# Routers with the tokens streaming in column groups, and block 0's choice made chunk by chunk

**Profile.** How to read it: one execution, slowest core, us unless ns; L and a number is a source line. 1 busy time by engine, 2 the same in 40 slices (tenths; PEclk the granted TensorE clock), 3 DMA queues, 4 the chain that set the end, 5 groups by cost and what they waited for, 6 DMA issues and landing times.

```text
span 686.4 us, 12626 instructions
## 1 busy us (share of the span) xinstructions
PE 612.2 (89%) x4114; PEld 480.5 (70%) x4114; DVE 401.8 (59%) x972; ACT 319.6 (47%) x698; POOL 204.0 (30%) x228
## 2 busy tenths in 40 slices
PE   4989998999999999998777979997978769999994
PEld 4868887899988888777455646665656547787663
DVE  6376657555545384757684766563534156666577
ACT  2213334566554334433354434543434458888542
POOL 0237540300005450400220003452456505555400
PEclk9999999999999999999989999999899989999998
DMA  9995563643325320351559526646730304554363
GB/s 320 273 62 171 164 209 96 204 119 116 110 70 181 72 62 1 112 138 30 130 158 211 114 80 174 154 154 181 141 70 3 50 18 142 162 159 140 111 213 106
DMA packets 90167, 88.85 MB, mean 129 GB/s; under 512 B 31407, under 2 KB 82690, under 8 KB 88290
## 3 DMA queue, kind: packets, MB, share of 16 engines
q1 hardware_dynamic: 81706, 69.14, 39.9%
q0 software_dynamic: 7888, 18.79, 8.8%
q10 hardware_dynamic: 512, 0.13, 0.1%
HBM read 51.44 MB, written 36.45 MB: 128 GB/s over the span
## 4 chain that ended last, share of the span: by engine, by line
PE 72%; DVE 15%; DMA 5%; issue 3%; ACT 3%; SPq 1%; POOL 0%; ACTq 0%; DVEq 0%; POOLq 0%
PE bank L925 10%; PE bank L1004 9%; PE bank L1036 6%; PE bank L757 5%; PE bank L1085 4%; PE bank L990 3%; PE bank L1142 3%; PE bank L850 3%; PE bank L945 3%; PE bank L1160 3%; PE bank L1117 3%; PE bank L1017 3%; DMA QS<-mT 2%; PE bank L802 2%; PE bank L1144 2%
## 5 line engine op out<-in xcount | busy, mean ns | idle before, releaser
L646 POOL DMA_INDIRECT slots<-xn,slot_of x64 | 66.1, 1032 | 133.8 <-DVE slot_of L1817 61.8
L2038 DVE TENSOR_REDUCE mneg<-bank 128x2 f32<-128x512 f32 (+1 forms) x96 | 62.6, 685 | 50.4 <-PE bank L1119 49.8
L670 POOL DMA_INDIRECT rets<-results,slot_of x32 | 34.2, 1070 | 108.8 <-DMA results<-ys 69.7
L743 POOL DMA_INDIRECT results_by_token<-ys,logits x47 | 45.5, 967 | 51.2 <-ACT ys L1486 49.9
L1942 DVE TENSOR_TENSOR xgl<-bank,xgh 128x256 f16<-128x256 f32 (+1 forms) x86 | 36.4, 424 | 38.5 <-ACT xgh L1463 37.9
L1568 ACT ACTIVATE exps_first_keys<-bank 128x512 f32<-128x512 f32 x64 | 35.2, 597 | 41.5 <-PE bank L1144 41.3
L1914 DVE TENSOR_TENSOR hf<-bank,sg 128x512 f32<-128x512 f32 x36 | 24.8, 688 | 47.4 <-PE bank L925 47.4
L1142 PE MATMUL bank<-QS,KS 101*128 101x256 bf16 (+1 forms) x256 | 37.7, 263 | 15.0 <-DMA QS<-mT 14.6
L1438 ACT ACTIVATE sg<-bank 128x512 f32<-128x512 f32 x36 | 21.5, 598 | 61.2 <-PE bank L925 61.2
L1117 PE MATMUL bank<-KS,QS 99*128 99x256 bf16 (+1 forms) x256 | 38.4, 259 | 10.4 <-DVE mneg L2038 9.4
L1949 DVE TENSOR_TENSOR hs<-bank,gs 128x176 f32<-128x176 f32 x86 | 29.3, 341 | 26.9 <-ACT gs L1469 23.7
(11 more groups left out here) (236 smaller groups left out, 1633.9 us busy)
## 6 DMA issues: line engine op xcount, KB each, us to landing
xn<-slots SPq DMA_DIRECT2D x86, 128.0 KB, 2.2
projection_parts<-parts SPq DMA_DIRECT2D x8, 768.0 KB, 3.9
QS<-projection_parts SPq DMA_DIRECT2D x16, 384.0 KB
KS<-projection_parts SPq DMA_DIRECT2D x16, 384.0 KB
slots<-zrow SPq DMA_DIRECT2D x1, 6016.0 KB, 27.1
results<-ys SPq DMA_DIRECT2D x39, 128.0 KB, 1.7
x<-in_x SPq DMA_DIRECT2D x8, 512.0 KB, 6.2
rets<-results_by_token SPq DMA_DIRECT2D x8, 512.0 KB, 7.0
```

The source lines that it names most:

```text
L646: pool.indirect_dma_start(out=slots_dram, out_offset=bass.IndirectOffsetOnAxis(ap=at, axis=0), in_=xn[:, t, :], in_offset=None).then_inc(s ...
L743: pool.indirect_dma_start(out=returned_dram, out_offset=bass.IndirectOffsetOnAxis(ap=returns_to[:, j:j + 1], axis=0), in_=ys1[:, j % YRING ...
L2038: dve.tensor_reduce(mneg[:, qt, first:first + 2 * heads - 1:2], PS[6 + p % 2][:].rearrange("p (n k) -> p n k", n=heads), AX.X, ALU.max, ne ...
```

**Old kernel.**

| | us |
|---|---|
| runs, median of 3 | 685.59 (684.63 to 689.01) |
| the profiled execution, whole | 689.09 |
| its span, first to last instruction | 686.4 |
| TensorE busy | 612.2 |
| VectorE busy | 401.8 |

**Task.**

```python
# block 0's mixture: 8 experts of 176, 2 chosen, and a gated shared part
logits = x @ router_weight.T
probs = softmax(logits); top_v, top_i = top_k(probs, 2)
top_v = top_v / top_v.sum(-1)
out = sum over the two experts of top_v * expert(x)
out = out + sigmoid(x @ shared_gate_w.T) * shared
# block 1's mixture: 16 experts of 176, 2 chosen
scores = sigmoid(xf @ gate_w.T); topv, topi = top_k(scores, 2)
topv = topv / topv.sum(-1)
```

**Patch.**

`router` now takes as the stationary operand 32 columns of the weights (`GROUP = 32`), the router's 9 or 16 and their neighbours, and streams 128 tokens past them; the four tiles of a chunk write to four column groups of one bank, so the logits come out with the experts on the partitions. ScalarE copies them to SBUF (`logits_copy`, into `lgT`), and one transpose on TensorE (`logits_by_token`) gives them by token: in block 0 to bank 1, 128 columns a chunk, in block 1 to the second part of the router's own bank. VectorE's reads take the first 9 or 16 of each 32.

In block 0 VectorE copies each chunk's logits to SBUF and picks the two best and their places from the logits themselves, chunk by chunk. The softmax over 8 experts is gone: the two best logits less the best go through the exponential (2 values a token), and `shares` divides by their sum. `shared_gate` and `shares` stand behind `own_tiles`. On TensorE chunk c's transpose back stands between the next chunk's transposes and its router, the last one behind `queries(0)`. The third tile of keys and values waits for the chosen experts, as the bank is no longer held by the logits.

In block 1 the transposes back are at the item after the router's (chunks 0 and 1), in `attention(0)` behind the first two score products of sequence 1 (chunk 2), and behind score product 10 (chunk 3), whose router has moved ahead of that product, with product 11 now before `values`. Left out below are renamed semaphores and the parameters that `best_values`, `best_experts` and `shares` lose or gain.

```diff
@@ -93,6 +94,16 @@
 def token(L, n):
...
+def logits(L, c, by_token):
+    return 2 * chunk(L, c) + 1 + by_token
+def routed(L, c):
+    return 5 * L + c + 1
 def once(L, n):
@@ -312,6 +323,8 @@
+        lgT = aT[:, 0, 0:P], zrow[:, 0:P]
         class Routing:
@@ -332,7 +345,7 @@
-        top0 = scratch[0][:, 7 * NTOK * E0:7 * NTOK * E0 + NTOK].rearrange("p (t e) -> p t e", e=1)
+        gate_logits = scratch[0][:, 6 * NTOK * E0:6 * NTOK * E0 + NTOK * G0].rearrange("p (t e) -> p t e", e=G0)
@@ -793,16 +806,21 @@
-                n, base, w = ((G0, 512, a0), (E1, 1024, a1))[L]
-                bank = PS[1 if L == 0 else 6 if c < 2 else TAIL_BANK]
-                for t in range(TPC * c, TPC * c + TPC):
-                    at = t if L == 0 else t % TPC
-                    for k in range(KT):
-                        w0_ = base + k * (KVR, VR)[L] + D
-                        mm = pe.matmul(bank[:, at * n:(at + 1) * n], xt[:, k, t * P:(t + 1) * P],
-                                       w[:, w0_:w0_ + n], start=(at == 0 and k == 0), stop=(k == 1),
-                                       skip_group_check=True)
+                w, base, row = ((a0, 512, KVR), (a1, 1024, VR))[L]
+                bank = PS[0 if L == 0 else 6 if c < 2 else TAIL_BANK]
+                for k in range(KT):
+                    for t in range(TPC):
+                        w0_, tok = base + k * row + D, (TPC * c + t) * P
+                        mm = pe.matmul(bank[t * GROUP:(t + 1) * GROUP, 0:P], w[:, w0_:w0_ + GROUP],
+                                       xt[:, k, tok:tok + P], start=(k == 0), stop=(k == 1), skip_group_check=True)
...
+            def logits_by_token(L, c):
+                pe.wait_ge(router_act, routed(L, c))
+                if L == 0 and c:
+                    pe.wait_ge(rt_vec, 3 * c - 2)
+                out_ = PS[1][:, c * P:(c + 1) * P] if L == 0 else PS[6 if c < 2 else TAIL_BANK][:, P:2 * P]
+                pe.transpose(out_, lgT[L], ident).then_inc(lg_ps, 1)
             def counts(L):
@@ -839,8 +857,7 @@
                 elif t == 2:
-                    pe.wait_ge(lsub_set, 1)
-                    pe.wait_ge(ex_set, 1)
+                    pe.wait_ge(chosen_set, 1)
@@ -1056,14 +1073,13 @@
-            front(0, 1)
-            front(0, 2)
-            router(0, 1)
-            front(0, 3)
-            router(0, 2)
-            router(0, 3)
+            for c in range(1, NCH):
+                front(0, c)
+                logits_by_token(0, c - 1)
+                router(0, c)
...
             queries(0)
+            logits_by_token(0, NCH - 1)
             keys_values(0, 0)
@@ -1199,6 +1215,8 @@
+                if c >= 0 and n == 2:
+                    logits_by_token(1, c)
@@ -1247,6 +1265,8 @@
                     scores(u + 1, 1)
+                if u == 0:
+                    logits_by_token(1, NCH - 2)
@@ -1289,14 +1309,18 @@
                     scores(u + 1, 9)
+                    if u == 0:
+                        router(1, NCH - 1)
                     scores(u + 1, 10)
+                    if u == 0:
+                        logits_by_token(1, NCH - 1)
+                        scores(u + 1, 11)
+                        pe.wait_ge(lg_read, NCH)
...
-                        if u == 0:
-                            router(1, NCH - 1)
-                            pe.wait_ge(lg_read, NCH)
...
-                    scores(u + 1, 11)
+                    if u:
+                        scores(u + 1, 11)
@@ -1355,6 +1379,11 @@
+            def logits_copy(L, c):
+                act.wait_ge(lg_ps, logits(L, c, False))
+                bank = PS[0 if L == 0 else 6 if c < 2 else TAIL_BANK]
+                act.activation(lgT[L], bank[:, 0:P], ACT.Copy).then_inc(router_act, 1)
             def weight_high(n):
@@ -1525,6 +1554,8 @@
             def chunk_before(k):
...
+                if c >= 2 and n == 1:
+                    logits_copy(1, c - 2)
@@ -1542,13 +1573,16 @@
             deviation(1)
             deviation(2)
             x_copies(0, 1)
+            logits_copy(0, 0)
             deviation(3)
             x_copies(0, 2)
+            logits_copy(0, 1)
             x_copies(0, 3)
-            act.wait_ge(lsub_set, 1)
-            act.activation(routes[0].ex, routes[0].lg, ACT.Exp)
-            act.activation(sgate[:], PS[1][:, 0:NTOK * G0].rearrange("p (t e) -> p t e", e=G0)[:, :, E0:G0], ACT.Exp,
-                           scale=-1.0).then_inc(ex_set, 1)
+            logits_copy(0, 2)
+            logits_copy(0, 3)
+            act.wait_ge(below_first, 1)
+            act.activation(sgate[:], gate_logits[:, :, E0:G0], ACT.Exp, scale=-1.0)
+            act.activation(routes[0].ex[:, :, 0:2], routes[0].pr[:, :, 0:2], ACT.Exp).then_inc(router_act, 1)
...
             relu_queries(0)
@@ -1617,6 +1651,7 @@
                 if u == 0:
                     x_copies(1, NCH - 1, (1,))
+                    logits_copy(1, NCH - 1)
@@ -1643,6 +1678,7 @@
             high_part(7, BOUNDARY_BANK[7])
+            logits_copy(1, NCH - 2)
             gate(0, 2 * NCH - 2)
@@ -1736,37 +1772,46 @@
-            def probabilities(step):
-                R = routes[0]
-                dve.wait_ge(lg_ps, NCH)
-                lg = PS[1][:, 0:NTOK * G0].rearrange("p (t e) -> p t e", e=G0)[:, :, 0:E0]
-                step(dve.tensor_reduce(top0[:, :, 0], lg, AX.X, ALU.max))
-                dve.tensor_tensor(R.lg, lg, top0.to_broadcast([P, NTOK, E0]), ALU.subtract).then_inc(lsub_set, 1)
-                dve.wait_ge(ex_set, 1)
-                step(dve.tensor_reduce(topsum[:, :, 0], R.ex, AX.X, ALU.add))
-                step(dve.reciprocal(topsum[:], topsum[:]))
-                step(dve.tensor_tensor(R.pr, R.ex, topsum[:].to_broadcast([P, NTOK, E0]), ALU.mult))
-                step(dve.tensor_scalar(sgate[:], sgate[:], 1.0, None, ALU.add))
-                step(dve.reciprocal(sgate[:], sgate[:]))
             def sigmoids(step):
...
-                dve.wait_ge(ex_set, once(1, 1))
+                dve.wait_ge(router_act, routed(1, NCH))
...
-            def best_values(L, step):
-                R = routes[L]
+            def gate_logits_copy(c, step):
+                dve.wait_ge(lg_ps, logits(0, c, True))
+                src = PS[1][:].rearrange("p (t e) -> p t e", e=GROUP)
+                step(dve.tensor_copy(gate_logits[:, TPC * c:TPC * c + TPC, :], src[:, TPC * c:TPC * c + TPC, 0:G0]))
+            def best_logits(c, step):
+                for t in range(TPC * c, TPC * c + TPC):
+                    ins = dve.max(topk[:, t, :], gate_logits[:, t, 0:E0])
+                step(ins)
+            def best_indices(c, step):
+                for t in range(TPC * c, TPC * c + TPC):
+                    ins = dve.max_index(topki[:, t, :], topk[:, t, :], gate_logits[:, t, 0:E0])
+                step(ins)
+            def below_first_logit():
+                dve.tensor_tensor(routes[0].pr[:, :, 0:2], topk[:, :, 0:2], topk[:, :, 0:1].to_broadcast([P, NTOK, 2]),
+                                  ALU.subtract).then_inc(below_first, 1)
+            def best_values(step):
+                R = routes[1]
...
-            def best_experts(L, tiles, step):
-                R = routes[L]
+            def best_experts(tiles, step):
+                R = routes[1]
@@ -1781,11 +1826,17 @@
-            def shares(step):
-                step(dve.tensor_tensor(topsum[:], topk[:, :, 0:1], topk[:, :, 1:2], ALU.add))
+            def shares(best, step):
+                step(dve.tensor_tensor(topsum[:], best[:, :, 0:1], best[:, :, 1:2], ALU.add))
...
-                step(dve.tensor_tensor(share[:], topk[:, :, 0:2], topsum[:].to_broadcast([P, NTOK, 2]), ALU.mult))
+                step(dve.tensor_tensor(share[:], best[:, :, 0:2], topsum[:].to_broadcast([P, NTOK, 2]), ALU.mult))
+            def shared_gate(step):
+                dve.wait_ge(router_act, routed(0, NCH))
+                step(dve.tensor_scalar(sgate[:], sgate[:], 1.0, None, ALU.add))
+                step(dve.reciprocal(sgate[:], sgate[:]))
             def label_shares():
@@ -1999,9 +2050,9 @@
             def read_logits(c):
-                dve.wait_ge(lg_ps, chunk(1, c + 1))
-                dve.tensor_copy(routes[1].lg[:, TPC * c:TPC * c + TPC, :].rearrange("p t e -> p (t e)"),
-                                PS[6 if c < 2 else TAIL_BANK][:, 0:TPC * E1]).then_inc(lg_read, 1)
+                dve.wait_ge(lg_ps, logits(1, c, True))
+                src = PS[6 if c < 2 else TAIL_BANK][:, P:2 * P].rearrange("p (t e) -> p t e", e=GROUP)
+                dve.tensor_copy(routes[1].lg[:, TPC * c:TPC * c + TPC, :], src[:, :, 0:E1]).then_inc(lg_read, 1)
             def first_shared_parts(n):
@@ -2108,17 +2159,22 @@
+            rstep = Steps(rt_vec, -1)
             for c in range(NCH):
...
+                if c == NCH - 1:
+                    gate_logits_copy(0, rstep)
...
-            rstep = Steps(rt_vec, -1)
-            probabilities(rstep)
-            best_values(0, rstep)
```

(32 more changed lines are left out.)

**Forecast.** TensorE, busy 612 of 686 us, was taken to bound the kernel. First block 3.1 plus second block 3.1 make 6.2 us, off the median 685.59: 679.4 us (chance 0.45), range 675.5 to 684.0.

**Effect.** Run time went down by 0.55%.

| us | before | after |
|---|---|---|
| median of 12 runs each | 688.22 (682.35 to 692.96) | 684.98 (682.18 to 688.77) |
| profiled execution, whole | 689.09 | 685.91 |
| its span | 686.4 | 684.1 |

The ratio of the times is 0.9945, with an interval of [0.9923, 0.9966]: the change gains 3.8 us (2.3 to 5.3). Forecast were 6.2 us and a time of 679.4, at most 684.0; the measured 684.98 lies outside that range. Two things put it there: a smaller gain, and a higher base, as the median of the three runs shown was 685.59 and that of twelve is 688.22.

The account below looks back on a forecast made before the run.

Parts of the forecast that it names:

- What bounds the kernel: Whole kernel: TensorE, busy 612 of 686 us; in the first 50 us also VectorE's choice of experts.
- Routers: Both blocks: a router in four column groups takes 0.55 us at full clock, 1.1 at half.
- groups that do not overlap: Rival, both blocks' routers: 3.6 us each at half clock, so slower by 6.9 us, 692.5; chance 0.06.
- The new turn: First block: transposes, copies, transpose back and router take 4.1 us a chunk; queries start at 25.4, against 29.86.
- The choice, the counts, the moved steps: First block: experts chosen at 33.8, counts at 36.5; moved gate and shares cost 1.2 us, key-value product at 42.6.
- First block: First block's whole term: the first key-value product moves from 45.7 to 42.6, 3.1 us gained.
- The clock rises earlier: Rival, first block: the new routers lift the clock, 2.8 us more, 9.0 in all, 676.6; chance 0.15.
- New waits: Rival, first block: TensorE's two waits of 1.9 us drop the clock, costing 2.7; gain 3.5, 682.1; chance 0.20.
- The second block up to the maxima: Block 1: shorter routers less transposes back gain 1.0 us each in chunks 0 and 1, 1.1 in chunk 3.
- The second block from the maxima to the end: Block 1: chunk 3's gain, between 0 and 1.1 by the maxima's transfer, taken as 1.1; whole block 3.1 us.
- the second block gives nothing: Rival, block 1: VectorE's combining and the maxima's transfer set its times; gain 3.1 to 4, 682; chance 0.14.
- A sign of being wrong: Signs: score products or second queries newly at half rate, routers of 3 us, counts after 38, last transfer unmoved.

Follow-up runs that it names:

- Run 4: The changed kernel with the last transpose back between the two halves of the queries, and gate and shares right behind the marking: 680.79 us, ratio 0.9919.
- block 0 alone: The changed kernel with block 1's router, order and reads put back as before, so only block 0 is changed: 684.55 us, ratio 0.9955.
- number 8: Run 4's kernel with unread products in seven TensorE waits around and in block 1's attention: 670.39 us, ratio 0.975.
- block 0 alone with the fill: The kernel with only block 0 changed, plus unread products in seven TensorE waits around and in block 1's attention: 676.08 us, ratio 0.9808.
- the fill: Unread products in seven TensorE waits around and in block 1's attention; added to the unchanged kernel: 676.60 us, and 680.25 us when repeated.
- early products: number 8 with further unread products in the first stage, around the first chunks' transposes and the first router: 671.84 us, ratio 0.9751.
- block 1 alone: The changed kernel with block 0 put back as before, so only block 1 is changed: 687.2 us, ratio 0.9998.

**Why the prediction was right and wrong.**

**What bounds the kernel.** Right. TensorE's shorter routers and the stretch of VectorE's choice were where the time was.

**Routers: right.** 0.57 us at the full clock for 0.55 forecast, 1.01 at the half for 1.1. The column groups overlap as the weighted values do; with no overlap it would have been 3.6. The rival of groups that do not overlap is false, and whatever changing the tiling costs is inside the 1.01 and 0.57.

**The new turn: right.** 4.25 us for 4.1, queries at 25.78 for 25.4. ScalarE's copy ends TensorE's wait in each turn, 1.23 us in the first and 0.85 in the others.

**The choice, the counts, the moved steps: right.** Counts at 36.26 for 36.5. The gate and the shares take 41.57 - 40.46 = 1.1 us on the way for 1.2, and the key-value product starts at 42.40 for 42.6. Run 4 undoes this step together with the place of the last transpose back, and has the product 1.7 to 2.0 us earlier. First block 3.30 us for 3.1, and block 0 alone gave 3.1 (0.6 to 5.5) in the time. That ScalarE's work on the queries ends only with VectorE's marking was not in my steps; it cost nothing, as the two end together.

**The clock rises earlier: false for the change itself.** Its queries take 5.22 us, so they still begin at the half clock. An earlier rise does happen, though. In number 8's trace, whose front is number 4's, TensorE's timeline reads:

```profile
24.31 0.33 PE L823 MATMUL bank<-cf,aT 128*128 128x128 f32 x1 [0.86 <-ACT aT L1400]
24.57 0.65 PE L814 MATMUL bank<-xt,a 128*32 128x128 f32 x16
```

Here the fourth router is already fast and the counts come 1.9 us earlier, after nothing but transposes and routers. In block 0 alone with the fill the same happens (counts at 34.02). That makes 2 of the 8 traces with the new routers and no early products; with the old routers it is 1 of 5, at 38.52 for 40.7 to 40.8. The size was 1.9 us for the 2.8 I gave; that the new routers are the cause is not shown. I had leaned on the Trainium skill ("TensorE: Matmul & The Clock Gate", Part 4), by which transposes don't count as busy for the clock. The trace of before agreed, this one neither bears the rule out nor refutes it, as routers stand between the transposes.

**New waits: a row misread.** I wrote that behind the wait of 2.84 us the next score products ran at half rate. The first one ran at full rate, 0.40 us at 350.58; half rate began behind a further wait of 0.42 us.

**The second block up to the maxima: right.** The forecast was 3.1 for three routers, less the transposes back. The traces have 6.22 - 3.30 = 2.92 us of it at max1 in the first trace, 3.11 in the second, and 2.70 with block 1 alone.

**The second block from the maxima to the end: this is the step that failed.** I wrote that the transfer's length depends on what else is in flight, so this gain lies between 0 and 1.1, and took 1.1 "as it is issued earlier by that much". The two 1.0 ahead of it I carried on without looking at what stands behind. The doubt belonged to the whole 3.1, as all of it passes through that transfer and through the waits of the attention. Block 1 alone brings 0.4 +- 1.5 us to the end, and 3.1 is outside its interval; on top of block 0's part it brings 1.3 +- 2.1 with all runs, so by these means the term, at 3.1, was some 2 to 3 us too large. A sign of being wrong that I had named is in the first trace: score products at half rate where they were not, at 372.47.

Of the rivals, *the second block gives nothing* named the gain best, 3.1 to 4 for 3.8, with *new waits give it back* close by at 3.5; their times of 682 missed by the base. The reason of the first was half right. VectorE's combining did not set the time, since the lead is there at the maxima. The transfer did in part in two traces, 6.29 and 6.03 us for 5.73, but took 4.39 in the change's second one. The other part is the mechanism of *new waits give it back*, which I had placed in the first block alone. There the second key-value product's wait of 1.82 us cost nothing: the query products behind it took 3.60. In the attention TensorE left the wait for the maxima at half rate in the traces with 2.42, 2.48, 4.11 and 4.42 us of it and at full rate in those with 3.27 and 3.82, and how long the half rate lasts differs by 3 us at one place.

**How far this is shown.** That lost clock takes time in the attention is shown by the fill: with the clock at 1.00 from 370 to 530 us, the kernel before is 8 to 11 us faster. That it takes back part of this change's gain is supported: with the fill the whole change brings 7.1 +- 2.0 us, the forecast 6.2 inside it, without the fill 4.3 +- 1.4, the forecast outside it. The two intervals still overlap, their difference is 2.8 +- 2.4, and it is taken between runs of different comparisons, which without the fill gave 3.2 and 5.8 among themselves. For block 1's part alone the fill settles nothing: 1.7 +- 2.35 by one estimate and 4.7 +- 3.2 by the other hold 0 to 3.1 between them. It stays open whether its gain is lost as a rule between the maxima and the end, or only in more executions than not, and whether that depends on block 0's part being there.

**The base and the range.** Single executions of before ran from 682 to 695 us, while the three I saw lay between 684.6 and 689.0. My range reached 4.6 us above the forecast, all of it for my own terms and none for the base. The time is 5.6 us over the forecast: 2.6 are the base, and 3.0 are the gain that is missing between the medians (688.22 - 684.98 = 3.2 against 6.2).

**What to carry to other kernels.**

Carry a gain only as far as the next wait that something else ends, and there ask two things: how long the awaited transfer is in several executions, and at which clock the engine will work behind it. A pair of profiles of one execution each can show a loss of 3 us that belongs to neither kernel; repeat the profile of the same kernel before naming a cause. Where TensorE waits for some microseconds at a time in a stage that it bounds, unread products in the waits can be worth more than the edit under study.

**What was not expected of the hardware.**

Filling seven waits with 14, 12 or 10 unread products gained 11.1 us on the kernel before in one comparison (676.60 against 687.72) and 7.9 in the other (680.25 against 688.11), with the change 16 to 17 us (671.60 and 671.13). The fastest of all was number 8, the last choice amid the queries with the fill: 670.39 us, ratio 0.975 [0.9704, 0.9795], against 0.9945 [0.9923, 0.9966] of the change as it was made. Whether it beats the filled change by more than chance is not settled, 670.39 against 671.60.

The fill is not free of falls: in the filled change the transfer was over by the end of the fill, TensorE then waited 1.88 us for VectorE, and the products behind that ran at half rate for some 3.5 us.

The first 30 us vary too. In the second trace of before with the fill, whose first stage is that of before, TensorE's timeline shows full rate at 17.84 to 21 us, and half rate again behind it (6.70 us for two routers, 1.85 for the one before):

```profile
17.84 1.85 PE L802 MATMUL bank<-a,xt 128*128 128x9 f32 x16
19.96 1.09 PE L788 MATMUL bank<-cf,xn 128*128 128x128 f32 x8 [0.27 <-DVE xn L1749]
20.89 6.70 PE L802 MATMUL bank<-a,xt 128*128 128x9 f32 x32
```

Its counts come at 38.52 instead of 40.78. So 2.3 us of the front belong to the execution, not to the kernel: two thirds of what the change gains there.

The small transfer of the maxima, of one size and at one place in the program, took 4.33 to 6.29 us over six traces of unfilled kernels, by itself 2 us of the time.
